# x1 transposed by VectorE and SBUF-to-SBUF transfers, with a new order of products in a turn

**Profiler page.** One profiled execution on the slowest core, in us unless ns is written; L12 is line 12 of the kernel. 1 busy time (PEld: TensorE's weight loads), 2 busy tenths in 40 slices (PEclk: granted clock), 3 DMA queues, 4 the chain that ended last, 5 costly groups with the idle time before them and its releaser, 6 DMA issues.

```text
span 433.5 us, 7570 instructions
## 1 busy us (share of the span) xinstructions
PE 424.8 (98%) x2688; PEld 384.3 (89%) x2688; DVE 349.3 (81%) x932; ACT 280.0 (65%) x569; POOL 193.4 (45%) x160
## 2 busy tenths in 40 slices
PE   7999999999999999999999999999999999999994
PEld 6889899898998989899898988989899898988994
DVE  4868698796978969698796978969698796968796
ACT  3685675767757586675767757586675767753763
POOL 2363364624536264354625536264354625532031
PEclk9999999999999999999999999999999999999998
DMA  7803105023060420505023060410505023010102
GB/s 260 281 31 100 47 2 191 5 62 133 0 197 2 109 86 18 177 0 189 8 64 132 0 196 0 126 72 23 174 0 183 12 65 131 2 50 0 51 0 98
DMA packets 15733, 35.49 MB, mean 82 GB/s; under 512 B 1744, under 2 KB 3024, under 8 KB 15696
## 3 DMA queue, kind: packets, MB, share of 16 engines
q1 hardware_dynamic: 15120, 34.48, 24.5%
q10 hardware_dynamic: 576, 0.52, 0.4%
HBM read 26.61 MB, written 8.39 MB: 81 GB/s over the span
## 4 chain that ended last, share of the span: by engine, by line
PE 92%; DVE 3%; DMA 1%; issue 1%; ACT 1%; POOL 1%; POOLq 0%; SPq 0%; DVEq 0%; ACTq 0%
PE psum L428 20%; PE psum L355 19%; PE psum L331 19%; PE psum L317 10%; PE psum L412 10%; PE psum L282 7%; PE psum L286 3%; PE psum L459 3%; DMA adj<-in_adj_t 1%; DVE wgt L843 0%; DVE wgt_l L835 0%; DVE adj_l L786 0%; PE psum L263 0%; DVE y_l L803 0%; ACT wgt_h L620 0%
## 5 line engine op out<-in xcount | busy, mean ns | idle before, releaser
L914 POOL TENSOR_TENSOR adj_l<-adj,adj_h 128x512 fp32r<-128x512 f32 x56 | 72.0, 1298 | 117.8 <-ACT adj_h L543 117.8
L428 PE MATMUL psum<-v_l,wgt_h 128*128 128x258 f32 x240 | 67.7, 282 | 0.0
L428 PE MATMUL psum<-v_h,wgt_l 128*128 128x258 f32 x240 | 67.7, 282 | 0.0
L428 PE MATMUL psum<-v_h,wgt_h 128*128 128x258 f32 x240 | 67.6, 282 | 0.0
L953 POOL TENSOR_TENSOR x1b<-x,bv 128x1024 f32<-128x1024 f32 x16 | 38.2, 2386 | 52.4 <-DVE u L692 51.2
L679 DVE TENSOR_TENSOR t_l<-psum,t_h 128x512 fp32r<-128x512 f32 x32 | 22.1, 691 | 43.8 <-ACT t_h L547 43.8
L637 ACT ACTIVATE wgt<-psum,c_key 128x512 f32<-128x512 f32 x60 | 40.9, 682 | 21.6 <-PE psum L331 21.4
L615 ACT ACTIVATE wgt_h<-wgt 128x512 fp32r<-128x512 f32 x60 | 37.7, 628 | 16.1 <-DVE wgt L855 16.1
L355 PE MATMUL psum<-adj_h,x_h 128*128 128x512 f32 x120 | 47.7, 402 | 0.3 <-POOL x_l L940 0.3
L355 PE MATMUL psum<-adj_l,x_h 128*128 128x512 f32 x120 | 46.6, 392 | 0.8 <-DVE adj_l L786 0.8
L331 PE MATMUL psum<-x1t_l,y_h 128*128 128x512 f32 x120 | 46.9, 391 | 0.0
(11 more groups left out here) (118 smaller groups left out, 1190.2 us busy)
## 6 DMA issues: line engine op xcount, KB each, us to landing
adj<-in_adj_t SPq DMA_DIRECT2D x64, 256.0 KB, 5.4
xin<-in_x SPq DMA_DIRECT2D x15, 512.0 KB, 5.9
out<-yout SPq DMA_DIRECT2D x15, 512.0 KB, 3.0
xin<-in_x ACTq DMA_DIRECT2D x4, 128.0 KB, 6.5
wq_f<-in_wq_bq SPq DMA_DIRECT2D x1, 258.0 KB, 6.0
w_f<-in_w SPq DMA_DIRECT2D x1, 256.0 KB, 5.7
wk_f<-in_wk SPq DMA_DIRECT2D x1, 256.0 KB, 5.9
wv_f<-in_wv_t SPq DMA_DIRECT2D x1, 256.0 KB, 6.2
```

Of the source, the lines that this page charges most:

```text
L428: last = nc.tensor.matmul(psum[:, Q_BANK[q], 0:VCOLS], st[:, k, q * P:(q + 1) * P], mv[:, k, :], start=(k == 0 and n == 0), stop=(k == BLO ...
L914: nc.gpsimd.tensor_tensor(adj_l[:, k, :], adj[:, m % RING, k, :], as32(adj_h[:, k, :]), ALU.subtract).then_inc(adjl_out, 1)
```

**Starting point.**

| | before |
|---|---|
| median of 3 runs, us | 434.96 (434.64 to 435.17) |
| profiled execution, us (its span) | 435.54 (433.5) |
| TensorE busy | 424.8 (98%) |
| VectorE busy | 349.3 (81%) |
| ScalarE busy | 280.0 (65%) |
| GpSimd busy | 193.4 (45%) |
| share of the chain that ended last | PE 92%, DVE 3%, DMA 1%, ACT 1% |
| DMA | 15733 packets, 35.49 MB |

**Computes.**

```python
def _L0_gnn_ref(x, a, kernel):
    t = jnp.einsum('bnm,bmf->bnf', a, x)
    out = jax.nn.relu(jnp.einsum('bnf,fd->bnd', t, kernel))
    mask = (jnp.sum((x != 0).astype(jnp.float32), axis=-1, keepdims=True) > 0).astype(jnp.float32)
    return out * mask

def _L1_gnn_ref(x, adj, Wq_w, Wq_b, Wk_w, Wk_b, Wv_w, Wv_b):
    query, keyt, value = x @ Wq_w.T + Wq_b, x @ Wk_w.T + Wk_b, x @ Wv_w.T + Wv_b
    weight = adj * jnp.exp(jnp.einsum('bqd,bkd->bqk', query, keyt))
    weight = weight / jnp.sum(weight, axis=2, keepdims=True)
    return jnp.einsum('bqk,bkd->bqd', weight, value)

x = _layernorm(x + _L0_gnn_ref(x, adj, L0_gnn_kernel))
x = _layernorm(x + _L1_gnn_ref(x, adj, Wq_w, Wq_b, Wk_w, Wk_b, Wv_w, Wv_b))
```

**Change tried.** For graphs 1 to 14, x1 is turned by one VectorE instruction in squares of 32 by 32, and sixteen SBUF-to-SBUF transfers then put the squares in their places; the splits into x1t_h and x1t_l read the result from SBUF instead of PSUM. Graphs 0 and 15 keep the transposes of TensorE. A turn becomes Y, V and S of graph m, T of graph m+2, Q of graph m, O of graph m+2. The banks are dealt anew, loads of x and the adjacency and their high splits move to a turn earlier, and the programs of the other engines are reordered to suit. The diff is cut to its core; the changes that only concern the first and last turns are left out in part.

```diff
-        Y_BANK = [4, 5]
+        Y_BANK = [0, 1]
         V_BANK = [6, 7, 2, 3]
-        S_BANK = [4, 5, 0, 1]
-        O_BANK = [2, 3]
-        Q_BANK = [4, 5, 6, 7]
-        X1T_BANK = [2, 3]
+        O_BANK = [4, 5]
         T_BANK = [0, 1]
-        FOLD_BANK = [4, 5]
-        BIAS_BANK = 6
+        FOLD_BANK = [2, 3]
+        BIAS_BANK = 2
...
+        def s_bank(m, half=0):
+
+            return V_BANK if half == 1 else [0, 1, 4, 5]
+
+        def q_bank(m):
+            return [0, 1, 6, 7] if is_last(m) else V_BANK
+
+        def x1t_bank(m):
+            return V_BANK if is_first(m) else T_BANK
+
+        def is_moved(m):
+
+            return exists(m) and not is_first(m) and not is_last(m)
+
+        def turned(m, c):
+
+            if is_moved(m):
+                return x1t_f[:, c, :].rearrange("p (g k j) -> p k g j", g=GROUPS, k=BLOCKS)
+            return psum[:, x1t_bank(m)[c], :].rearrange("p (k g j) -> p k g j", g=GROUPS, k=BLOCKS)
+
+        def by_node(tile, c):
+            return tile[:, c, :].rearrange("p (k g j) -> p k g j", g=GROUPS, k=BLOCKS)
...
+            def move_squares(m):
+
+
+                reach(sp, x1s_out, m - 1, 1, 1)
+                reach(sp, x1tl_out, m - 1, 2, 2)
+                for g in range(GROUPS):
+                    for b in range(GROUPS):
+                        sp.dma_start(x1t_f[b * SQUARE:(b + 1) * SQUARE, :, g * P:(g + 1) * P],
+                                     x1s[g * SQUARE:(g + 1) * SQUARE, b::GROUPS, :, :].rearrange("p c k j -> p c (k j)")
+                                     ).then_inc(x1t_moved, 16)
...
+                if exists(m) and exists(m + 3):
+                    reach(sp, r_out, m + 1, 2, 2)
+                    reach(sp, xsum_out, m + 1, 1, 1)
+                    load_x(m + 3)
+                if exists(m) and is_moved(m + 1):
+                    move_squares(m + 1)
+                if exists(m + 1) and exists(m + 3):
 
                     for k in range(BLOCKS):
-                        reach(sp, wgt_out, m - 1, 4, k + 1)
-                        load_adj(m + 2, k)
-                    reach(sp, r_out, m, 2, 2)
-                    if is_first(m):
-                        sp.wait_ge(xsum_out, 1)
-                    load_x(m + 2)
+                        reach(sp, wgt_out, m, 4, k + 1)
+                        load_adj(m + 3, k)
+                if is_first(m + 1):
+                    reach(sp, r_out, m + 1, 2, 2)
+                    reach(sp, xsum_out, m + 1, 1, 1)
+                    load_x(m + 3)
...
-                    reach(pe, u_out, m - 1, 4, 2)
+                    reach(pe, tl_out, m + 1, 2, 2)
...
-                    if k == 2 and exists(m + 1):
-
-                        reach(pe, tl_out, m + 1, 2, 2)
+                    if k == 2:
+
+                        reach(pe, r_out, m + 1, 2, 2)
...
-                if exists(m + 1) and not is_last(m + 1):
-                    if is_first(m + 1):
-
-                        fold_weights()
-                        pe.wait_ge(w0h_out, 1)
-                        pe.wait_ge(w0l_out, 1)
-                    make_o(m + 1)
                 if is_last(m + 1):
                     make_x1t(m + 1, 0)
                     make_x1t(m + 1, 1)
+                if is_first(m + 2):
+                    make_first_t()
+
+                    fold_weights()
+                    pe.wait_ge(w0h_out, 1)
+                    pe.wait_ge(w0l_out, 1)
+                elif exists(m + 2):
+                    make_t(m + 2, 0)
+                    make_t(m + 2, 1)
+                if is_first(m + 1):
+                    pe.wait_ge(id_in, 16)
+                    make_x1t(m + 1, 0)
+                    make_x1t(m + 1, 1)
+                    fold_biases()
                 if is_last(m):
                     make_last_attention(m)
                 elif is_last(m + 1):
...
                 elif exists(m):
                     for q in range(BLOCKS):
                         make_attention(m, (q,))
-                if is_first(m + 2):
-                    make_first_t()
-                elif exists(m + 2):
-                    make_t(m + 2, 0)
-                if is_first(m + 1):
-                    make_t(m + 2, 1)
-                    pe.wait_ge(id_in, 16)
-                    make_x1t(m + 1, 0)
-                    make_x1t(m + 1, 1)
-
-                    fold_biases()
-                elif exists(m + 1) and exists(m + 2):
-                    make_x1t(m + 1, 0)
-                    make_x1t(m + 1, 1)
-                    make_t(m + 2, 1)
+                if exists(m + 2):
+                    make_o(m + 2)
...
+            def split_x1t(m):
+                for c in range(CHUNKS):
+                    if is_moved(m):
+                        act.wait_ge(x1t_moved, 16 * GROUPS * GROUPS * m)
+                    else:
+                        reach(act, x1t_mm, 0 if is_first(m) else 1, 2, c + 1)
+                    nc.scalar.activation(by_node(x1t_h, c), turned(m, c), ACT.Copy).then_inc(x1th_out, 1)
...
                 if now:
-                    if later:
-                        split_adj(m + 2, 0)
-                        split_adj(m + 2, 1)
                     if is_first(m):
                         act.wait_ge(bias_out, 1)
                     for fo in range(CHUNKS):
                         reach(act, y_mm, m, 2, fo + 1)
-                        nc.scalar.activation(y_h[:, fo, :], psum[:, y_bank(m)[fo], :], ACT.Identity,
+                        nc.scalar.activation(y_h[:, fo, :], psum[:, Y_BANK[fo], :], ACT.Identity,
                                              bias=y_bias[:, fo:fo + 1]).then_inc(yh_out, 1)
-                    if later:
-                        split_adj(m + 2, 2)
-                        split_x(m + 2)
+                if after:
+                    scale_x1(m + 1, 0)
+                    scale_x1(m + 1, 1)
+                if now:
                     for pair in range(2):
                         reach(act, v_mm, m, 2, pair + 1)
                         b = V_BANK[2 * pair]
...
-                        if is_last(m + 1) and k < 2:
-                            scale_x1(m + 1, k)
                         if k:
                             split_weights(k - 1)
+                        if exists(m - 1) and k < 2:
+                            normalise(m - 1, k)
                     split_weights(BLOCKS - 1)
-                    if later:
-                        split_adj(m + 2, 3)
-                if exists(m - 1) and not is_last(m - 1):
+                if is_last(m):
                     normalise(m - 1, 0)
                     normalise(m - 1, 1)
-                if after and later:
-                    scale_x1(m + 1, 0)
-                    scale_x1(m + 1, 1)
+                if is_last(m + 1):
+                    split_x1t(m + 1)
                 if later:
                     split_t(m + 2, 0)
-                if after:
-                    for c in range(CHUNKS):
-                        reach(act, x1t_mm, m + 1, 2, c + 1)
-                        nc.scalar.activation(x1t_h[:, c, :], psum[:, X1T_BANK[c], :], ACT.Copy).then_inc(x1th_out, 1)
-                if later and not is_first(m + 2):
-                    sum_x(m + 2)
+                    if not is_first(m + 2):
+                        sum_x(m + 2)
+                    split_t(m + 2, 1)
+                if after and not is_last(m + 1):
+                    split_x1t(m + 1)
+                if exists(m + 3):
+                    if m + 3 > 1:
+                        split_x(m + 3)
+                    for k in range(BLOCKS):
+                        split_adj(m + 3, k)
...
-                    nc.vector.tensor_tensor(x1t_l[:, c, :], psum[:, X1T_BANK[c], :], as32(x1t_h[:, c, :]),
+                    nc.vector.tensor_tensor(by_node(x1t_l, c), turned(m, c), as32(by_node(x1t_h, c)),
...
+            def turn_squares(m):
+                reach(dve, x1_out, m, 2, 2)
+                reach(dve, x1_out_act, m, 2, 2)
+                nc.vector.transpose(x1s[:, :, :, :].rearrange("p b k j -> p k b j"),
+                                    x1[:, :, :].rearrange("p k (b j) -> p k b j", b=SQUARES)).then_inc(x1s_out, 1)
...
+                if now:
+                    for fo in range(CHUNKS):
                         reach(dve, yh_out, m, 2, fo + 1)
-                        nc.vector.scalar_tensor_tensor(y_l[:, fo, :], psum[:, y_bank(m)[fo], :], y_bias[:, fo:fo + 1],
+                        nc.vector.scalar_tensor_tensor(y_l[:, fo, :], psum[:, Y_BANK[fo], :], y_bias[:, fo:fo + 1],
                                                        as32(y_h[:, fo, :]), ALU.add, ALU.subtract).then_inc(yl_out, 1)
-                if is_last(m + 1):
-                    add_input(m + 1)
-                if finish:
-                    find_variances(m - 1, (0, 1))
+                        if after and fo == 0:
+                            normalise_first(m + 1, 0)
+                            normalise_first(m + 1, 1)
```

(195 more changed lines are left out.)

33 lines of the change are left out of this document (8 added, 25 removed).

**After the run.** The edit cost 14.5% of the run time.

The changed kernel takes 498.0 us (495.0 to 500.0, median of 4 runs) against 435.0 us before. The ratio is 1.1445, with a 95% interval of 1.1407 to 1.1482. The profiled execution took 499.35 us, with a span of 497.6 us.

The account below looks back on a forecast made before the run. TensorE, busy throughout a 26.00 us turn, bounds the kernel; 12.2 us off it gives about 422.8 us. A loop without TensorE makes a likely turn 26.3 us, so 4 us are lost instead: 438.5 us, range 423 to 453.

Parts of the forecast that it names:

- TensorE is relieved: On TensorE, x1's transposes and the longer next product cost 0.87 us a turn; 14 graphs lose them, 12.2 us in all.
- where TensorE would wait: Ahead of the next graph's scores: they need the second y_l, which VectorE makes after Q's sums, O's statistics and normalising.
- the loop without collisions: VectorE's 15.1 us plus ScalarE's 10.3 us at most, less overlap: 25 to 26 us, against the 25.1 us TensorE needs.
- The loop without TensorE: From y_l: VectorE's squares, v_l, c_key; ScalarE's exponentials, splits, normalisings, t_h, sums of x; VectorE's t_l to y_l and normalise.
- the price and the place of the collisions: Three GpSimd adjacency splits beside VectorE's squares, v_l and shifts add 0.5 to 1.5 us on top of the loop.

**Why the prediction was wrong.**

The forecast was 438.5 us, in a range of 423 to 453, with slower as the likeliest outcome (0.55). The kernel got slower, but by 63 us and not by 4.

**The main cause.** VectorE operations on SBUF operands stood still until a GpSimd operation beside them was done, inside a chain on which TensorE now waits. With three GpSimd operations (x_l, one block of adj_l, x1b) cut to 8 columns and every order unchanged, the changed kernel took 438.7 instead of 498.0 us. That accounts for 59.3 of the 63 us lost. In that run the low split of the transposed x1 (x1t_l) took 680 instead of 1233 ns, and the operation that forms the variance of the second layer norm (var) 162 instead of 931 ns. Nothing on TensorE or VectorE had waited for the results that were cut, so it is the running beside each other that cost. The kernel before had such a collision too (28.2 us for 31 small shifts, whose median is 0.15 us) and paid nothing, since TensorE hardly waited for VectorE there (2.2 us in all).

**Right: TensorE is relieved.** The prediction took 12.2 us off TensorE for 14 graphs without transposes. With GpSimd's three operations cut TensorE was busy for 414.4 us, against 424.8 us in the kernel before: 10.4 us.

**Right: where TensorE would wait.** It named the second y_l, behind the residual sum, the statistics and the normalising of a later graph, as what S waits for. That is the wait of the changed kernel: 53.1 us in 15 turns, where the kernel before had none there.

**Nearly right: the loop without collisions.** It summed a loop of 25 to 26 us "without TensorE". The loop that bound in all 15 turns of the changed kernel runs through TensorE: S, T and three quarters of Q, then VectorE to the second y_l. With GpSimd's three operations cut it was 5.73 + 5.44 + 4.33 + 10.90 = 26.40 us in one turn and 26.2 us on average over 14. That is near the sum, but by another path, and that this run's 438.7 us meets the forecast of 438.5 is luck, since the forecast had collisions in it. The loop without TensorE exists too. It bound when VectorE made both y_l first, and the time was 500.4 us; one turn of it took 31.5 us, and without what x1t_l and var lost in it against the run with GpSimd cut (4.50 - 1.19 and 1.83 - 0.20 us) it would be about 26.6 us, an estimate.

**Wrong: the price and the place of the collisions.** The prediction saw two shifts take 2.12 us beside GpSimd and put 0.5 to 1.5 us a turn on squares, v_l and shifts. In the changed kernel the squares (1234 ns) and v_l (669 ns) were not drawn out. The two shifts of a turn still were, to 0.89 us beside three adj_l, some 0.6 us more than two take at their median; but they come behind the second y_l, outside the loop that bound, and the run that took 438.7 us left them so. What cost the time were operations that the prediction did not look at: x1t_l, whose first operand the change moved from PSUM to SBUF, and var, which came to stand beside x1b. These two collisions cost 38.7 us in all (15.6 for x1t_l and 23.1 for var), or 2.6 us for each of 15 turns, and the wait ahead of S fell by 38.9 us when they were gone. The trace of the kernel before had both sides of this: its x1t_l, read from PSUM, was not drawn out beside the same x1b (VectorE and GpSimd timeline before):

```profile
205.56 1.29 DVE L745 TENSOR_TENSOR x1t_l<-psum,x1t_h 128x512 fp32r<-128x512 f32 x2
...
203.74 2.38 POOL L953 TENSOR_TENSOR x1b<-x,bv 128x1024 f32<-128x1024 f32 x1 [2.73 <-DVE u L692]
```

The Trainium skill, page "SBUF — State Buffer", section "Who interferes with whom", states that a VectorE instruction with two SBUF inputs contends with a GpSimd instruction that reads SBUF, that one with at most one SBUF input outside the two-port modes does not, and that the later one blocks. The traces agree: 0.65 us each from PSUM, the first beside x1b, and up to 2.39 us from SBUF beside x_l and adj_l. The section lists tensor_scalar among the operations that can contend when their operands meet certain conditions. Var is one, and took 1.83 us for two beside x1b; no run here shows in which mode it ran.

**Missing: the clock.** The prediction let TensorE run at full clock after a wait, and put nothing on it. In the changed kernel waits of 2.0 to 5.5 us stood ahead of S, and the granted clock in the first 3.5 us of S was then 0.66 and 0.50 in one turn, the lower of the two levels (1.2 GHz) for part of it. S took 7.1 to 8.3 us in 11 turns and 5.7 us in the four whose clock stayed up. The price is the 21.0 us by which TensorE's busy time fell, with the same instructions, once the collisions were removed; S alone, 15 times, took 85.7 instead of 106.6 us. A turn nearly adds up: 26.2 us without collisions, 2.6 us for them and 1.4 us for the clock (21.0 over 15) are 30.2 us. From the first S to the fifteenth the changed kernel needed 425.1 us, 30.4 us a turn, where the prediction had 26.3.

**The two parts of the change.** With the new order kept and the transposes given back to TensorE the kernel took 461.4 us. So the route through squares and transfers cost 36.6 us on top of the order, although it takes the transposes off TensorE, and the order without it lost 26.5 us. In that run var was still drawn out (928 ns, 23.0 us in all more than with GpSimd cut) and TensorE still waited 23.3 us for y_l. How the order alone would fare without its collisions was not tried.

**What to carry to other kernels.**

When a change moves an operand of a VectorE operation from PSUM to SBUF, look for what GpSimd runs at that moment. The same holds for a small operation on SBUF that a new order puts beside GpSimd: here one of 0.16 us took up to 1.77 us beside one of 2.4 us. When work of a well-loaded engine (VectorE, 80% here) comes to stand between two products of the busiest engine, add the whole loop in program order, collisions and all, and price a wait of TensorE above its length where its clock falls behind it (21 us here on 39 us of waits that went). When a wait disappears in an experiment and the time does not fall, look for the loop that took its place. In turn, an engine that stands still beside another costs nothing as long as nobody waits for it: the shifts of the kernel before lost more than 20 us in that way.

**What the runs showed of the hardware.**

- The same wait of 3.2 us ahead of S was followed by S at 5.7 us in some turns (starts 127.79 and 189.30) and at 7.3 us in others (start 248.47). A wait of 1.95 us was once followed by S at 7.3 us (start 36.54), while with TensorE's transposes given back all 15 waits, up to 2.0 us, left the clock at 0.999.
- Beside GpSimd's x1b (2.39 us) an operation on two elements a partition took 1.83 us for two, while bn_aggr right ahead of it, beside the same x1b, took 0.38 us for four.
- In the changed kernel sixteen transfers of 32 KB took 10.2 us to issue from one queue and 1.9 us each (median) to land; ScalarE waited for them 3.9 us in the whole run, so the transfers were not what was slow.
